# Graph attention: four buffers for the kept edges and another order of spreading, summing, picking and decoding

### What is the reference?

```python
h = jnp.maximum(_layernorm(x, axis=-1), 0.0)
h_prime = (h @ weight.T).reshape(n, heads, f_out)
alpha_src = jnp.sum(h_prime * att_src, axis=-1)
alpha_dst = jnp.sum(h_prime * att_dst, axis=-1)
C = alpha_src[None, :, :] + alpha_dst[:, None, :]
adj_t = adj.T[..., None]
tau = adj_t * jnp.exp(jnp.maximum(0.2 * C, C))
att_weights = tau / jnp.sum(tau, axis=1, keepdims=True)
z = jnp.einsum('mnh,nhf->mhf', adj_t * att_weights, h_prime)
out = x + z.reshape(n, heads * f_out) + bias
```

### What does the change do?

`edge_rows` gets four buffers in place of two, and the copy into it waits for an older sum accordingly. On TensorE both spreads of a pair stand ahead of the sum of the pair two before it. On ScalarE the exponentials of pair s-2 stand ahead of the copy of the steps of pair s. On VectorE the sources of pair s-1 are picked between finding and decoding of pair s. `LAST_ORDER` has a fourth column, for chunks packed between the two spreads, and new numbers. Every index `edge_rows[:, u, ...]` becomes one by `at.pair % EDGE_BUFFERS`; that is shown once.

```diff
-    LAST_ORDER = ((0, 1, 2), (2, 4, 4), (4, 6, 7), (7, 9, 10), (10, 12, 12), (12, 14, 14), (14, CHUNKS, CHUNKS))
+    LAST_ORDER = ((0, 2, 2, 3), (3, 4, 5, 5), (5, 7, 7, 8), (8, 9, 10, 10), (10, 11, 12, 12), (12, 13, 13, 14), (14, 15, 15, CHUNKS))
...
+    EDGE_BUFFERS = 4
...
-        edge_rows = sb("edge_rows", [P, 2, NB, LW])
+        edge_rows = sb("edge_rows", [P, EDGE_BUFFERS, NB, LW])
...
# TensorE, slot
                     if c == 1:
                         spread(at, 0)
+                        spread(at, 1)
                         if s is None or s >= 2:
                             sum_edges(lagged(at, 2))
-                        spread(at, 1)
...
# TensorE, pairs 24 to 31
-            for at, (first, before_steps, before_spread) in zip(here, LAST_ORDER):
+            for at, (first, before_steps, before_spread, between) in zip(here, LAST_ORDER):
                 pack_last(first, before_steps)
                 steps(at)
                 pack_last(before_steps, before_spread)
                 spread(at, 0)
+                pack_last(before_spread, between)
+                spread(at, 1)
                 sum_edges(lagged(at, 2))
-                spread(at, 1)
             last = here[-1]
             steps(last, 0)
             spread(last, 0)
             steps(last, 1)
+            spread(last, 1)
             sum_edges(lagged(last, 2))
-            spread(last, 1)
...
# ScalarE
             def keep_edges(at, b):
 
-                q, u = q_of(at), at.pair % 2
-                act.wait_ge(S["summed"], q + 1)
+                q = q_of(at)
+                if not isinstance(q, int) or q >= EDGE_BUFFERS:
+                    act.wait_ge(S["summed"], q + (3 - EDGE_BUFFERS))
                 act.wait_ge(S["edges_spread"], 2 * q + (b + 1))
-                nc.scalar.copy(edge_rows[:, u, b * BLOCKS:(b + 1) * BLOCKS, :].rearrange("p (k b) c -> p k b c", k=2),
+                nc.scalar.copy(edge_rows[:, at.pair % EDGE_BUFFERS, b * BLOCKS:(b + 1) * BLOCKS, :].rearrange("p (k b) c -> p k b c", k=2),
                                edge_view(ps_edge)).then_inc(S["edges_kept"], 1)
...
                     if c == 0:
-                        keep_steps(at)
                         if s is None or s >= 2:
                             exponentials(lagged(at, 2))
+                        keep_steps(at)
...
                 keep_last_codes(first, before_steps)
+                exponentials(lagged(at, 2))
                 keep_steps(at)
-                exponentials(lagged(at, 2))
                 keep_last_codes(before_steps, before_spread)
-                for b in range(PAIR):
-                    keep_edges(at, b)
+                keep_edges(at, 0)
+                keep_last_codes(before_spread, between)
+                keep_edges(at, 1)
                 store(lagged(at, 3))
             last = here[-1]
             keep_steps(last, 0)
+            keep_edges(last, 0)
             exponentials(lagged(last, 2))
             keep_steps(last, 1)
             store(lagged(last, 3))
-            keep_edges(last, 0)
             keep_edges(last, 1)
...
# VectorE
             def slot(at, s):
-                decode(at, find_codes(at))
+                found = find_codes(at)
                 if s is None or s >= 1:
                     pick_sources(lagged(at, 1))
+                decode(at, found)
                 if s is None or s >= 2:
                     logits(lagged(at, 2))
```

More of the change, by code:

```diff
@@ L123, in gat_kernel @@
     IN_FLIGHT = 2
-    assert BP % 2 == 0 and CHUNKS % RING == 0 and sum(LAST) == WIDE and LAST[-2:] == (1, 1)
+    EDGE_BUFFERS = 4
+    assert BP % EDGE_BUFFERS == 0 and CHUNKS % RING == 0 and sum(LAST) == WIDE and LAST[-2:] == (1, 1)
     assert len(LAST_ORDER) == 2 * BP - 1 and LAST_ORDER[BP - 1][1] >= CHUNKS // 2
@@ L565, in sum_edges @@
                     b, e = k // BLOCKS, k % BLOCKS
-                    last = pe.matmul(sums[:, b * VAL:(b + 1) * VAL], edge_rows[:, u, block, C_HOT:LW],
+                    last = pe.matmul(sums[:, b * VAL:(b + 1) * VAL], edge_rows[:, at.pair % EDGE_BUFFERS, block, C_HOT:LW],
                                      gathered[:, u, block, HEADS:], start=(e == 0), stop=(e == BLOCKS - 1))
@@ L984, in pick_sources @@
                     dve.wait_ge(S[f"gathered{u}"], half(at) * (16 * NB))
-                got = edge_rows[:, u, own]
+                got = edge_rows[:, at.pair % EDGE_BUFFERS, own]
                 st.mark(v.tensor_tensor(place[:, own].rearrange("p (b e) -> p b e", e=BLOCKS),
@@ L1011, in logits @@
                     dve.wait_ge(S[LAST_GATHERED[part]], half(at) * (16 * NB) * (1 - part) + 16 * BLOCKS)
-                v.tensor_tensor(logit[:, own, :], gathered[:, u, own, 0:HEADS], edge_rows[:, u, own, C_DST:C_DST + HEADS],
+                v.tensor_tensor(logit[:, own, :], gathered[:, u, own, 0:HEADS], edge_rows[:, at.pair % EDGE_BUFFERS, own, C_DST:C_DST + HEADS],
                                 ALU.add).then_inc(S["logit_added"], 1)
```

### What does the profiler show before the change?

One profiled execution on the slowest core, in us unless ns is written; L12 is line 12 of the kernel. 1 busy time (PEld: TensorE's weight loads), 2 busy tenths in 40 slices (PEclk: granted clock), 3 DMA queues, 4 the chain that ended last, 5 costly groups with the idle time before them and its releaser, 6 DMA issues.

```text
span 878.6 us, 18071 instructions
## 1 busy us (share of the span) xinstructions
PE 489.9 (56%) x6161; PEld 467.2 (53%) x6161; DVE 489.0 (56%) x2055; ACT 180.5 (21%) x375; POOL 447.5 (51%) x422
## 2 busy tenths in 40 slices
PE   0556526365756656554556565654655576576643
PEld 0456426365656555543556465554655476575643
DVE  5632148164766186635656386617665468686842
ACT  1121203221222212121221222221222132222210
POOL 1252303733665537550765356552765266767673
PEclk9985656677777767666777777766677776787767
DMA  8999999999999999999999999999999998997221
GB/s 240 404 401 389 397 402 404 391 400 398 394 392 379 394 399 384 393 387 348 393 381 377 390 390 371 396 369 368 393 377 391 385 372 292 340 297 188 47 52 35
DMA packets 119032, 305.31 MB, mean 348 GB/s; under 512 B 11255, under 2 KB 44951, under 8 KB 118928
## 3 DMA queue, kind: packets, MB, share of 16 engines
q1 hardware_dynamic: 96624, 273.75, 83.1%
q0 software_dynamic: 13600, 26.21, 9.4%
q10 hardware_dynamic: 8720, 4.20, 1.6%
HBM read 299.69 MB, written 8.65 MB: 351 GB/s over the span
## 4 chain that ended last, share of the span: by engine, by line
DMA 78%; issue 7%; POOL 5%; DVE 5%; SPq 3%; PE 0%; POOLq 0%; DVEq 0%; ACT 0%
DMA ring<-in_adj 75%; POOL gathered L458 5%; DMA gathered<-node_table,src_idx 2%; SPq L353 1%; DVE codes_left L897 0%; DVE top_at L895 0%; SPq L381 0%; DVE top_at L906 0%; DVE top_code L891 0%; SPq L355 0%; DVE top_code L902 0%; PE ps_edge L566 0%; SPq L361 0%; DVE rest L932 0%; DVE bit_at L957 0%
## 5 line engine op out<-in xcount | busy, mean ns | idle before, releaser
L458 POOL DMA_INDIRECT gathered<-node_table,src_idx x384 | 411.9, 1073 | 340.9 <-DVE src_idx L1002 199.5
L511 PE MATMUL ps_codes<-pack_w,ring 128*128 128x22 bf16 x4096 | 123.6, 176 | 222.9 <-DMA ring<-in_adj 221.7
L511 PEld LDWEIGHTS ps_codes<-pack_w,ring 128*128 128x128 bf16 x4096 | 118.8, 100 | 232.1 <-issue 157.9
L551 PE MATMUL ps_edge<-row_steps,of_target 128*128 128x149 f32 x768 | 159.3, 376 | 46.4 <-ACT edge_rows L718 36.0
L551 PEld LDWEIGHTS ps_edge<-row_steps,of_target 128*128 128x128 f32 x768 | 142.6, 256 | 53.7 <-issue 41.9
L566 PE MATMUL ps_sum<-gathered,edge_rows 128*128 128x132 f32 x744 | 112.1, 318 | 28.7 <-DVE gathered L1028 28.7
L566 PEld LDWEIGHTS ps_sum<-gathered,edge_rows 128*128 128x128 f32 x744 | 110.2, 233 | 31.3 <-DVE gathered L1028 31.1
L718 ACT COPY edge_rows<-ps_edge 128x894 f32<-128x894 f32 x64 | 57.9, 905 | 249.9 <-PE ps_sum L566 181.5
L891 DVE MAX8 top_code<-codes 128x8 f32<-128x352 f32 x64 | 30.4, 515 | 84.9 <-ACT codes L666 84.9
L666 ACT COPY codes<-ps_codes 128x176 f32<-128x176 f32 x112 | 34.6, 309 | 190.9 <-PE ps_codes L511 178.7
L1028 DVE TENSOR_TENSOR gathered<-gathered 128x1536 f32<-128x1536 f32 (+1 forms) x33 | 56.4, 1710 | 1.1
(11 more groups left out here) (122 smaller groups left out, 585.3 us busy)
## 6 DMA issues: line engine op xcount, KB each, us to landing
ring<-in_adj SPq DMA_DIRECT2D x112, 2048.0 KB
ring<-in_adj SPq DMA_DIRECT2D x16, 1024.0 KB
ring<-in_adj SPq DMA_DIRECT2D x16, 512.0 KB
ring<-in_adj SPq DMA_DIRECT2D x32, 256.0 KB
gathered<-node_table,src_idx POOLq DMA_INDIRECT x384, 2.6
out<-z_out ACTq DMA_DIRECT2D x31, 128.0 KB, 7.1
node_table<-gathered POOLq DMA_DIRECT2D x12, 264.0 KB, 7.1
const_sb<-in_consts SPq DMA_DIRECT2D x1, 631.0 KB, 8.8
```

What stands on the lines that cost most here:

```text
L458: pool.indirect_dma_start(gathered[:, u, b, 0:ROW], None, table[:, :], bass.IndirectOffsetOnAxis(src_idx[:, u, b:b + 1], 0), bounds_check= ...
L511: last = pe.matmul(ps_codes[:, stage, at_code:at_code + CPC], halves[:, s, t, b, :, 1], pack_w[:, t, :], start=(t == 0), stop=(t == ROWS - 1))
L551: last = pe.matmul(ps_edge[:, e // 3, (e % 3) * LW:(e % 3 + 1) * LW], of_target[:, b, e * P:(e + 1) * P], row_steps[:, u, b, ROW_AT:], sta ...
```

### How fast was the old version?

| what | value |
| --- | --- |
| time, median of 3 runs | 878.97 us (877.26 to 879.22) |
| profiled execution, its own time | 880.54 us |
| span of the profiled execution | 878.6 us |
| TensorE, VectorE, ScalarE, GpSimd busy | 56%, 56%, 21%, 51% |
| memory read and written | 299.69 MB and 8.65 MB |
| chain that ended last | DMA 78%, issue 7%, GpSimd 5%, VectorE 5% |

### Faster or slower?

Change in run time: -1.1%.

The changed kernel takes 868.03 us (median of 4 executions, 866.16 to 869.90); the kernel before took 879.10 us beside it (877.26 to 879.24). The ratio is 0.9886, with a 95% interval of 0.9869 to 0.9903: 11.1 us, 1.1% faster. The profiled execution of after, with 866.16 us of its own and a span of 864.3 us, is the fastest of its four, and the profiled one of before, with 880.54 us, is above the median; so the two traces show 14.3 us between them, some 3 us more than the medians.

What follows compares the result with a forecast made beforehand. The adjacency stream bounds the kernel until about 692 us, then gathers and waits around them; pair 31 starts near 700.6 + 8 x 17.2 = 838.2, 12.4 us earlier, with the tail unchanged: 867 us, range 859 to 875.

Steps and rivals of the forecast that it cites:

- the other side: Last stretch: exponentials ahead of the steps hold them back until a gather lands; kernel ends about 889 us; slower, chance 0.10.
- only the end can gain: Whole kernel: adjacency chunks set the pace up to about 790 us; the change pays only from about 692 us on.
- Picking ahead starts pair 23's gathers 4.8 us earlier: Start of the last stretch: with sources picked before decoding, pair 23's first gather starts near 700.6 us, from 705.37.
- 12.4 were forecast: End of the kernel: pair 31's first gather starts near 838.2 us, 12.4 us earlier than the 850.62 before.
- The ring through the gathers: Last pairs: gather, weighing, finding, decoding, picking, gather two pairs on; from 18.7 to 16.5 us a pair.
- a new ring: Last pairs: picking waits for kept edges and decoding for picking; with steps, signs, spreads and copies, 17.2 us a pair.
- 8 x 17.2 = 137.6 us: Pairs 23 to 31: eight pairs at 17.2 us each, added to a first gather near 700.6 us.
- Four buffers and both spreads ahead of the sum: ScalarE's copies of edges: these two parts of the change take out their wait of 4.90 us.
- a ring of 20 us: Last pairs: steps held back and the sum behind both spreads make a pair 20 us; kernel ends at about 889 us.

### Why was the prediction right?

The time (867 us forecast, 868.03 measured) and the way to it held, with one term missed and one idea of the other side turned round. **The main cause: in the last nine pairs the twelve gathers a pair set the end, and the change started them 4.6 us earlier and shortened the pace from 18.2 to 17.3 us a pair. The earlier start comes of picking ahead of decoding by itself; the shorter pace only came where picking ahead and early edges (four buffers, both spreads ahead of the sum) stood together. Picking ahead alone made the kernel 11.5 us slower (889.54 against 878.04 us), all the rest without it 1.8 us faster (876.22), and both together 11.1 us faster (868.03 against 879.10).** The new numbers in `LAST_ORDER` had no part that shows: with the old ones the changed kernel took 868.13 us.

- That only the end can gain, since the adjacency stream fills the time until then: largely right. Of the 14.1 us by which the last gather moved in the two traces, 11.7 lie after the last full band.
- Picking ahead starts pair 23's gathers 4.8 us earlier (700.6 from 705.4): right, 4.56 us from the start of finding. In every run with picking ahead that stretch took 8.13 to 8.15 us, and in both without it 12.70 and 12.72.
- Missed: a small gain ahead of that. The codes of the last full band were found from 690.25 us on, 2.42 us earlier than before. With picking ahead alone finding started at 692.76; in the five runs that kept the four buffers, each with one other part undone or moved, between 689.00 and 691.22. The four buffers are the one new part that all of these share; but each is a single trace and no run had the buffers by themselves, so this stays open. Nor is the 2.4 us kept in every execution: a run that differs from the changed kernel in the very last slot alone (picking ahead there too) started finding at 689.00, yet its pair 29 was gathered from 802.51 on, against 800.44. There the second spread of pair 24 and the sum of pair 22 took 3.33 and 3.84 us (1.76 and 2.86 in the changed kernel's trace), and pair 24's gathers waited 3.1 us for that sum. So the 14.1 us belong to the fastest execution of the changed kernel; the medians give 11.1, where 12.4 were forecast.
- The ring through the gathers shrinks from 18.7 to about 16.5 us a pair, and a new ring (picking, decoding, steps, signs, two spreads, two copies, and picking again) of 17.2 us takes its place: right. Up to 830 us logits waited 19.0 us for gathers before, and 3.6 after. The trace of the changed kernel shows that ring closed in 16.8 us in the slot of pair 28, and 17.0 us a pair from pair 23 to pair 29. Only the last step but one was longer, 19.3 us, since in the last slot picking still stands behind a decoding; that the sum of 8 x 17.2 = 137.6 us met the measured 138.1 so closely is in part luck, as the other pairs were a little faster. Putting that picking ahead as well gave the 2.3 us back at the next pair (867.95 us): there the gathers waited for a sum, which had become later, and started 19.6 us behind the pair before in place of 16.8.
- Four buffers and both spreads ahead of the sum take the wait for the sum out of the copies: right; the prediction gave this no price of its own. From 690 to 830 us ScalarE's copies waited 48.4 us for sums before, and not at all after. By the waits in the code this order needs more than two buffers: with two, the copy of a pair's first spread would wait for the sum of the pair two before, that sum would stand behind the second spread, and the second spread waits for the copy. With the buffers kept but the sum put back between the spreads, the whole gain was gone (879.25 us, 18.9 us a pair).
- The feared way to the other side, exponentials ahead of the steps that hold the steps back: turned round. In the changed kernel the exponentials run at 771.23 us, the steps are copied at 772.28, when their products are done. With the steps put ahead again weighing waited 1.4 to 2.5 us for the exponentials in six slots, and the kernel took 873.51 us. The price of a ring of 20 us, put at 889 us, was met elsewhere: picking ahead alone ran at 19.9 us a pair and took 889.54.

### What carries over to other kernels?

When stages of successive items overlap, each order of work on an engine closes rings through other engines; a reordering that opens one can close another. Sum the new ring from durations before moving one piece: here the piece that brought the gain cost 1.4% by itself, and its companions brought 0.2% without it, so whoever had judged each part by itself against the kernel before would have thrown picking ahead away, and the gain with it. Once such a ring has the length of the slowest engine's own pace (16.8 us both here), look for the next thing that waits before shortening it further: the last picking, put ahead as well, won 2.3 us and gave them back at the next pair.

### What did the runs show of the hardware?

The same work on TensorE took up to twice the time at another place in the order, at another granted clock. The columns of the windows below are stretch and length in us, busy us and count of TensorE, weight loads, VectorE, ScalarE and GpSimd, then the granted clock and the transfers. In the kernel before, a sum and the second spread behind it:

```profile
767.90:773.60 5.70, 5.65 (x24) 5.34 (x24) 5.23 (x18) 0.00 (x0) 4.48 (x5) 0.50 1.16 305
...
774.60:776.50 1.90, 1.81 (x21) 1.81 (x22) 1.45 (x10) 0.00 (x0) 1.60 (x2) 1.00 1.16 291
```

In the changed kernel, a first spread, then the second spread and the sum right behind it:

```profile
773.40:776.90 3.50, 3.35 (x12) 2.99 (x12) 3.35 (x9) 1.06 (x3) 2.89 (x3) 0.51 0.96 269
777.90:782.50 4.60, 4.51 (x45) 4.53 (x46) 3.37 (x14) 0.90 (x1) 3.40 (x4) 1.00 1.04 281
```

The same 24 matmul instructions of a sum took 5.65 us in the kernel before, behind 6.67 us of idle time, at 0.50 of the clock (1.2 GHz), and 2.86 us in the changed one right behind a spread, at 1.00 (2.4 GHz). The 12 of a spread took 3.35 us at 0.51 and 1.76 us at 1.00. The first spreads ran mostly at the lower clock in either kernel, 3.22 and 3.25 us on average. Of the second spreads, all 32 took 1.76 us before; in the changed kernel 15 of them took about 3.3, 13 of these in pairs 0 to 19, ahead of the last stretch. So over the whole run the mean of an instruction of a spread rose from 376 to 417 ns, that of a sum fell from 318 to 285, and TensorE's busy time rose from 489.9 to 497.6 us in a faster kernel. By the two durations of a spread, some 1.6 us of the ring of 16.8 (an estimate) are the first spread at the lower clock. The Trainium skill, "TensorE: Matmul & The Clock Gate", section "What's actually happening", states that the clock has these two states and that activity, not a boost, releases the full one. The rows agree: the sum at 0.50 came behind 6.67 us without work, the first spread at 0.51 behind 3.48 us without work and then 3.1 of slow steps and packing, and the stretches at 1.00 behind 5.65 and 6.5 us of work with short pauses.

A gather's row on GpSimd ends long before its rows are there: the last one ends at 852.26 us in the changed kernel and is waited for until 853.52, and while the stream runs pair 23's last gather ends at 721.46 in the kernel before and is waited for until 726.41. The Trainium skill, "Perfetto Trace Analysis", section "DMA Instruction — SWDGE (GPSIMD)", says that such a slice ends when the descriptors are written and not when the data have landed. The trace agrees, with 1.3 and 5.0 us in between. Whoever sums a ring through a gather has to take the second number.
